# Summing the states of a selective scan in PSUM: matrix products with an identity, or accumulated transposes

**Profiler page.** The page is one execution under the profiler, slowest core; times in us unless marked ns, Lnnn a source line. Parts: engine busy times, 40 slices in busy tenths (PEclk is TensorE's granted clock), DMA queues, the critical chain, the costliest instruction groups (busy, mean ns, idle before and its releaser), DMA issues. The chain is left out here.

```text
span 4381.5 us, 55085 instructions
## 1 busy us (share of the span) xinstructions
PE 3443.4 (79%) x16064; PEld 1847.8 (42%) x16160; DVE 2494.5 (57%) x4239; ACT 2566.7 (59%) x5827; POOL 1723.7 (39%) x1428
## 2 busy tenths in 40 slices
PE   5787888777878787887878787787787787877776
PEld 1244344444434444344443444434444444444443
DVE  5655655656565554665556656565565656656433
ACT  4455556565665655556555565656656565565554
POOL 2353442534334353343533425344243443435332
PEclk9799999999999999999999999999999999989998
DMA  2000000000000000000000000000000000000000
GB/s 79 3 1 1 5 1 6 1 1 6 1 6 1 1 6 1 6 1 1 6 1 6 1 6 1 1 6 1 6 1 1 6 1 6 1 1 3 1 3 3
DMA packets 18384, 20.52 MB, mean 5 GB/s; under 512 B 768, under 2 KB 17152, under 8 KB 17792
## 3 DMA queue, kind: packets, MB, share of 16 engines
q1 hardware_dynamic: 18048, 16.44, 1.1%
HBM read 12.24 MB, written 4.19 MB: 4 GB/s over the span
## 5 line engine op out<-in xcount | busy, mean ns | idle before, releaser
L1428 POOL TENSOR_TENSOR hc<-hst,Cs 128x512 f32<-128x512 f32 x512 | 654.5, 1278 | 1242.0 <-DVE hst L1198 1203.9
L1198 DVE TENSOR_TENSOR_SCAN hst<-dA,bank 128x512 f32<-128x512 f32 x512 | 624.8, 1220 | 323.1 <-ACT dA L893 147.8
L548 PE MATMUL bank<-W,xs 128*128 128x512 f32 x960 | 515.5, 668 | 136.6 <-DVE tmp L1339 133.0
L522 PE MATMUL bank<-hc,C 128*128 128x512 f32 x1024 | 583.8, 656 | 31.5 <-POOL hc L1428 31.5
L899 ACT COPY Cs<-bank 128x512 f32<-128x512 f32 x512 | 298.3, 583 | 307.5 <-PE bank L535 274.2
L1190 DVE TENSOR_TENSOR bank<-u,bank 128x512 f32<-128x512 f32 x512 | 351.5, 686 | 208.5 <-PE bank L535 206.5
L1487 POOL TENSOR_TENSOR oT<-tmp 128x512 f32<-128x512 f32 x256 | 324.4, 1267 | 347.5 <-DVE tmp L1339 196.4
L1502 POOL TENSOR_TENSOR Pm<-Pm,rinv 128x512 f32<-128x512 f32 x256 | 271.0, 1059 | 425.3 <-DVE rinv L1352 406.0
L1024 ACT ACTIVATE Pm<-bank,mx 128x128 f32<-128x128 f32 x1024 | 363.0, 372 | 125.5 <-DVE mx L1359 125.5
L893 ACT ACTIVATE dA<-delta,neg_a 128x512 f32<-128x512 f32 x512 | 370.9, 724 | 44.6 <-DVE hst L1198 43.6
L535 PE MATMUL bank<-parts,sel 96*128 96x512 bf16 x1024 | 338.4, 410 | 74.1 <-issue 30.2
(11 more groups left out here) (220 smaller groups left out, 5996.8 us busy)
## 6 DMA issues: line engine op xcount, KB each, us to landing
W<-wpack SPq DMA_DIRECT2D x1, 4498.0 KB, 13.8
x_tok<-x SPq DMA_DIRECT2D x16, 256.0 KB, 2.9
out<-xa SPq DMA_DIRECT2D x16, 256.0 KB, 2.2
rot<-tables SPq DMA_DIRECT2D x2, 512.0 KB, 16.6
wc_f<-taps SPq DMA_DIRECT2D x1, 1024.0 KB, 19.4
C<-cpack SPq DMA_DIRECT2D x1, 721.0 KB, 15.0
Pm<-mask SPq DMA_DIRECT2D x1, 320.0 KB, 15.3
tmp<-rowpack SPq DMA_DIRECT2D x1, 256.0 KB, 17.5
```

Source lines behind the costliest of these rows:

```text
L522: mm(y_acc[:, :], ident, hc[:, k % 2, :], start=(k == 0), stop=(k == 2 * NS - 1))\
L548: mm(b[:, :], weights, rhs, start=True, stop=True).then_inc(full(ring, job), 1)
L1198: v.tensor_tensor_scan(o, a, b, 0.0, ALU.mult, ALU.add).then_inc(sem("a_h"), 1)
L1428: g_.tensor_tensor(hc[:, k % 2, :], hst[:, k % 2, :], Cs[:, k % 2, :], ALU.mult)\
```

**Old kernel.**

- median of 3 runs: 4382.27 us (4371.91 to 4396.6)
- profiled execution: 4383.26 us, span 4381.5 us
- VectorE busy: 2494.5 us (57%)
- ScalarE busy: 2566.7 us (59%)
- GpSimd busy: 1723.7 us (39%)
- mean granted TensorE clock: 0.927
- TensorE idle before the accumulation, ended by GpSimd's hc: 31.5 us
- VectorE idle before it reads y_acc: 7.3 us in 16 waits

**Task.**

```python
def _selective_scan(x, x_proj_w, dt_proj_w, dt_proj_b, A_log, Dp):
    ...
    deltaA = jnp.exp(delta[..., None] * A)
    BX = delta[..., None] * Bm[:, :, None, :] * x[..., None]
    ...
    _, hs = jax.lax.associative_scan(comb, (deltaA, BX), axis=1)
    y = jnp.einsum('blds,bls->bld', hs, Cm)
    return y + Dp * x
y = _selective_scan(x, x_proj_w, dt_proj_w, dt_proj_b, A_log, D)
xb = x[:, ::-1]
yb = _selective_scan(xb, x_proj_b_w, dt_proj_b_w, dt_proj_b_b, A_b_log, D_b)
return y + yb[:, ::-1]
```

**Change tried.** Each accumulation by one matmul with the identity stationary and hc moving becomes four transposes, each with a 128x128 block of hc stationary and the identity moving, accumulated into the same bank. The bank then holds y with tokens on the partitions. Once per batch ScalarE copies it to SBUF (ytok, in the space of xc), TensorE turns it back with four more transposes into the same bank, and VectorE waits for those.

```diff
+        ytok = xc
...
-                    mm(y_acc[:, :], ident, hc[:, k % 2, :], start=(k == 0), stop=(k == 2 * NS - 1))\
-                        .then_inc(sem("a_yacc"), 1)
+                    for q in range(NT):
+                        last = mm(y_acc[:, q * P:(q + 1) * P], hc[:, k % 2, q * P:(q + 1) * P], ident,
+                                  start=(k == 0 and q == 0), stop=(k == 2 * NS - 1), is_transpose=True,
+                                  skip_group_check=True)
+                    last.then_inc(sem("a_yacc"), 1)
...
                     accumulate(2 * NS - 2)
                     accumulate(2 * NS - 1)
+                    pe.wait_ge(*step("a_ytok", i))
+                    for q in range(NT):
+                        last = nc.tensor.transpose(y_acc[:, q * P:(q + 1) * P], ytok[:, q * P:(q + 1) * P], ident)
+                    last.then_inc(sem("a_yback"), 1)
...
                     nc.scalar.copy(Cs[:, k % 2, :], b[:, :]).then_inc(sem("a_Cs"), 1)
+                if hi == 2 * NS:
+                    yield A_END
+                    act.wait_ge(*step("a_yacc", i))
+                    act.wait_ge(*step("a_gate", i))
+                    nc.scalar.copy(ytok[:, :], y_acc[:, :]).then_inc(sem("a_ytok"), 1)
...
                     yield A_END
-                    dve.wait_ge(*step("a_yacc", i))
+                    dve.wait_ge(*step("a_yback", i))
```

**After the run.** The kernel needs nearly the same time, 0.42% less.

The changed kernel takes 4375.72 us (median of 20 runs, 4370.83 to 4379.78) against 4393.63 us of the kernel before, measured beside it (4371.91 to 4409.19): a ratio of 0.9958, 95% interval 0.9949 to 0.9968. That is 18 us, where 95 were forecast. The profiled execution has a span of 4369.2 us at a mean granted clock of 0.903; before, 4381.5 us at 0.927. That 0.927 is near the top of what the kernel before shows: 0.918 to 0.928 in the 35 executions that ran beside the experiments, while the changed kernel stayed at 0.902 to 0.906 in its twenty. So the fall of the clock in an ordinary pair is some 0.02.

The account below looks back on a forecast made before the run. Bound mostly by TensorE's in-order stream, partly by waits for other engines: about 245 us less TensorE work, minus 24 to 40 us at batch ends, leaves about 210, of which some 95 arrive: 4285 us, between 4190 and 4400.

Parts of the forecast that it names:

- What TensorE saves: In the 512 accumulations: four transposes at 0.66 us replace 1.14 us each, about 245 us less TensorE work.
- The new end of each batch: Once per batch: ScalarE's copy, four transposes and waits around them cost 1.5 to 2.5 us, 24 to 40 in all.
- about half of 210 us as arriving, less a little for the clock: Over the whole kernel: of about 210 us to be won, some 95 us arrive after longer waits and slower matmuls.
- The clock's term: In TensorE's remaining matmuls: a lighter TensorE pauses more, the granted clock falls, and a little of the gain goes back.
- The way to the other side: Remaining TensorE work: transposes hold the clock worse, 6% lower gives back some 200 us, about 4430 us; chance of slower 0.11.
- Absorption by waits: Where TensorE already idles, 938 us in all: time saved in such slots becomes longer waiting, so about half of 210 us arrives.

**Why the prediction was wrong.**

It forecast 4285 us, 95 us faster; measured were 18 us (4375.72 against 4393.63).

- **What TensorE saves: close.** Forecast were 0.66 us of busy time for four transposes in place of 1.14 us for one accumulation, 245 us in all. Measured are 365.7 / 512 = 0.71 us and 218 us. At full clock an accumulation holds TensorE 0.44 us, where it held it 0.86 us.
- **The new end of each batch: too high, and of little weight.** Forecast were 24 to 40 us for copy, turning back and waits. With this end added to the kernel before, it cost 5 to 22 us; with it left out of the changed kernel, the time moved by 1 us.
- **The step that failed: "about half of 210 us as arriving, less a little for the clock".** Of 210 us less work for TensorE it put some 105 us to waits and some 10 us to the clock. In the two profiled executions, of 207 us less work (218 less 11 for the turning back) 146 us became idle time of TensorE, 49 us went into slower execution of its unchanged products, and 12 us arrived. Both terms were too small, the one for the clock by the larger factor.
- **The clock's term.** The mean granted clock fell from 0.927 to 0.903 and time at the lower clock grew from 640 to 848 us. With idle products put into TensorE's waits, the clock rose to 0.932 and the changed kernel fell from 4375.72 to 4339.33 us; the kernel before gained only 18 us from the same products.
- **The way to the other side: right that the clock gives back, not shown in why.** It was said that transposes might hold the clock up worse than products. With the accumulation as a plain matmul over 256 columns, which at full clock takes TensorE as long as the four transposes (0.43 against 0.44 us), the clock was 0.890, under their 0.905. So taking work from TensorE lowers the clock without any transpose; why it did so more with the plain products was not found. The 4430 us named for this way do not follow from its terms either: 4382 less 210 plus 200 is 4372, and 4477 if half of the 210 arrives.
- **Absorption by waits: right in kind, larger than put.** TensorE's idle time grew by 146 us. In the steps 5 to 10 of a scan TensorE was busy for 2.0 us less and 0.7 us arrived (medians of fifteen batches), for the next broadcast waits until VectorE's scan has read the bank. In the following stretch it was again 2.0 us less, and 1.1 us arrived. From there to the end of the batch it took 1.2 us longer, and the median batch was 266.2 us in both kernels.

The main cause of the small gain: the work taken from TensorE became idle time in front of waits for other engines, and with more idle time the clock fell, so that the remaining products ran slower. The number that shows the second half is the kernel with 32 instead of 512 columns accumulated. It takes most of the accumulation away and is 1.34% slower than the kernel before, 4459.16 us, with a clock of 0.866. The Trainium skill, "TensorE: Matmul & The Clock Gate", section "What's actually happening", puts it so: "the default state is throttled, and activity releases the throttle." The traces agree: 0.866, 0.890 and 0.927 with 32, 256 and 512 columns.

How the loss divides between the two is open. The 146 us of idle time and the 49 us of slower products are what TensorE shows, but a slower product also makes another engine late, and TensorE then waits for it. The idle products brought 36 us back at a clock of 0.932; no run held both kernels at one clock. Nor can a line be drawn through the runs, for the batches do not change length in proportion to the work: the median batch took 266.2 us before and after the change and with the idle products in the kernel before, 262.8 us with them in the changed kernel, 269.6 with 256 columns and 273.0 with 32.

**What to carry to other kernels.**

When TensorE is the busiest engine but waits often, a saving on it must be priced twice: by the stretch in which it falls (does TensorE or another engine end it?), and by the clock that the longer pauses may cost for all other products. Taking out work is a cheap probe of that: if the kernel with the work left out is not faster, the work does not simply add to the time. It is no bound on a quicker form, though: here half of the columns left out made the kernel 0.15% slower, and the transposes made it 0.42% faster. Keeping TensorE busy in its waits gave the changed kernel 36 us; shortening the waits was not tried. And one stretch of one batch can mislead: it showed 2.94 us where the median was 1.10 us.

**What the runs showed of the hardware.**

- Leaving out work made the kernel slower: 512, 256 and 32 columns gave ratios of 1, 1.0015 and 1.0134 to the kernel before.
- Products that add zero, put where TensorE would have waited, made both kernels faster, the kernel before by 18 us (clock 0.927 to 0.948) and the changed one by 36 us (0.903 to 0.932).
- Four accumulated fp32 transposes of 128x128 hold TensorE for 0.44 us at full clock, one fp32 product of 128x128 with 128x512 for 0.86 us; at half clock 0.91 and 1.71 us.
- Of two kernels whose accumulation takes TensorE equally long at full clock, the one with transposes had the higher clock (0.905 against 0.890) and was 31 us faster. The reason was not found.
- Transposes can run at full clock: 384 of the 512 sets of four were wholly in it.
